# A norm clamp moved from VectorE to ScalarE, and a softmax multiply moved from GpSimd to VectorE

## The chip, the cores and the metric

The kernel runs on one core of a Trainium2 chip. A core has TensorE (matrix multiplies into PSUM), VectorE, ScalarE, GpSimd and SyncE, each with its own in-order queue; they wait for each other by semaphores. The metric is the time of one execution in microseconds (us), as the median of several runs. In the rows, PE is TensorE (PEld its weight loads), DVE is VectorE, ACT is ScalarE, POOL is GpSimd and SP is SyncE.

## The reference

Four blocks of attention and feed-forward run over x of 32 sequences x 64 tokens x 128 features. The last one, L3_ffn, is a small transformer of six layers; the change lies in it alone. Cut to what matters, one layer of it computes

```python
def l2norm(t):
    return t / jnp.maximum(jnp.linalg.norm(t, axis=-1, keepdims=True), 1e-12)

def attn_layer(x, Wqkv, qs, ksc, Wo):          # 16 heads of 64, window 32
    q, k, v = jnp.split(x @ Wqkv, 3, -1)       # then split into heads
    q = l2norm(q) * qs
    k = l2norm(k) * ksc
    q = q * cos * scale + rotate_half(q) * sin * scale
    k = k * cos * inv + rotate_half(k) * sin * inv
    out = local_attention(q, k, v)             # softmax(8 q k + mask) v
    return out @ Wo

for i in range(DEPTH):
    x = attn_layer(shift_tokens(x), Wqkv[i], q_scale[i], k_scale[i], Wo[i]) + x
    x = ffn_layer(shift_tokens(x), ln_g[i], ln_b[i], W1[i], b1[i], W2[i], b2[i]) + x
```

## The kernel before, in words

`local_transformer` works on tiles of 128 tokens (two sequences), 16 per layer and 96 in all, which the code calls units and numbers by n. Four tiles make a group of 512 tokens, on which the feed-forward part works. Each engine runs the same list of steps, n = -2 to 103; r = n modulo 4 says where in the group a step stands, and the text calls it step 0 to 3. Everything is unrolled, and the order on each engine is the order of the calls in its `step(n, r, g)`. It is a software pipeline: in step n the softmax belongs to tile n, the turning of q and k to tile n + 1, and their projection, rotation and norms to tile n + 2.

For tile n + 2, TensorE projects q into psA and k into psB (`project_qk`). ScalarE squares both (`square`, L1318). VectorE forms from PSUM the two parts of the rotation (`rotary_parts`): `straight` (L1425) and, in two instructions, `crossed` (L1428), first for q and, after the softmax sum, for k. GpSimd adds the parts (`add`, L1278). VectorE sums the squares to 16 + 16 norms per token (`sum_norms`, L1434) and clamps them at 1e-24 (L1437). ScalarE turns them into 1/norm by Ln and Exp (`norm`, L1337 and L1340), each with its own table load ahead, and GpSimd scales the rotated q and k by them (`scale_by_norm`, L1284). In the next step TensorE transposes them (`turn`, L1159): q early, k after the turn of p; each turn also waits until VectorE has read the PSUM tile that it overwrites (`parts_ready`, after `crossed`). ScalarE copies the results to qT and kT (L1324), and the scores of the next tile wait for kT.

For tile n, VectorE takes the row maximum (L1471), subtracts it (L1474), ScalarE applies exp (L1378), VectorE sums (L1485) and inverts (L1487), GpSimd multiplies p by the inverse (L1300), and TensorE transposes p (`turn_p`, L1166). On GpSimd that multiply stands ahead of the two adds:

```python
if is_unit(n):
    pool.wait_ge(*sig("inv_ready").got(n + 1))
    nc.gpsimd.tensor_tensor(v3(p[:], H), v3(p[:], H), cols(rsum[:]), ALU.mult).then_inc(sig("p_ready").sem, 1)
if is_unit(n + 2):
    add(n + 2, 0)
    add(n + 2, 1)
```

The feed-forward work of earlier groups is spread over the four steps: in steps 0 and 2 the output projection (L1177) follows the turn of k on TensorE; in step 1 the centring and the second feed-forward product (L1185, L1213) stand ahead of the turn of p, and ScalarE forms the layer norm's deviation behind `norm`; in step 3 a hidden product (L1205) follows the turn of k, and ScalarE ends with a Gelu (L1346).

Of the kernel before, what the change touches and what calls it, by code (L numbers as in the profile page):

```python
# [17 lines left out]
ALU = mybir.AluOpType  # L18
ACT = mybir.ActivationFunctionType
AX = mybir.AxisListType  # L20

P = 128
# [8 lines left out]
H, DH = 16, 64  # L31
HP = H // 2
INNER = H * DH
EXPERTS = 8
LN_EPS = 1e-5
DEPTH = 6
WINDOW = 32
FF = int(D * 4 * 2 / 3)
# [35 lines left out]
class Kernel:  # L74
# [12 lines left out]
    def sig(self, name):  # L87
        return self.signals[name]
# [431 lines left out]
def loads_common(k):  # L520

    nc, d, load = k.nc, k.dram, loader(k)
    with nc.Block() as block:

        @block.sync
        def _(sp):
            load(sp, "x", k.x[:], d["x"].rearrange("(t p) d -> p t d", p=P))
            load(sp, "x", k.ctxT[:], d["ctxT"])

        @block.scalar  # L530
        def _(act):
            for n, t in (("ident", k.ident), ("eye2", k.eye2), ("phase", k.phase), ("eps", k.eps)):
                load(act, "consts", t[:], d[n])
            load(act, "consts", k.down[:], d["down"].partition_broadcast(P))

        @block.gpsimd
        def _(pool):

            for signal in k.signals.values():
                pool.sem_inc(signal.sem, 1)  # L540

        @block.vector
        def _(dve):
            for n in ("x", "consts"):
                dve.wait_ge(k.loaded[n].sem, k.loaded[n].count)

    Signal.constants = k.loaded["consts"]
# [466 lines left out]
def local_transformer(k, out):  # L1014

    nc, x, ident, d = k.nc, k.x, k.ident, k.dram
    x2 = x[:].rearrange("p t d -> p (t d)")
    rows_out = out.rearrange("(t p) d -> p t d", p=P)
    sig = k.sig
# [1 line left out]
    UNITS, GROUPS = DEPTH * NT, DEPTH * NG  # L1021
    LAST = (DEPTH - 1) * NG

    NORM_UP = 2.0 ** 20
    scale = 8.0 * NORM_UP
    with ExitStack() as ctx:
        stored = Signal(ctx.enter_context(nc.semaphore("stored")))
# [11 lines left out]
        norm_sums, norms = sb("norm_sums", [P, 2 * H]), sb("norms", [P, 2 * H])  # L1039
# [12 lines left out]
        def is_unit(n):  # L1052
            return 0 <= n < UNITS
# [21 lines left out]
        with nc.Block() as block:  # L1075
# [197 lines left out]
            @block.gpsimd  # L1273
            def _(pool):
                def add(n, which):
                    pool.wait_ge(*sig("parts_ready").got(2 * n + which + 1))
                    pool.wait_ge(*sig("qk_scaled").got(2 * (n - 1) + which + 1))
                    nc.gpsimd.tensor_tensor(rotated[:, which, :], straight[:, which, :], crossed[:, which, :],  # L1278
                                            ALU.add).then_inc(sig("qk_rotated").sem, 1)

                def scale_by_norm(n, which):
                    pool.wait_ge(*sig("qk_rotated").got(2 * n + which + 1))
                    pool.wait_ge(*sig("qk_turned").got(2 * (n - 1) + which + 1))
                    nc.gpsimd.tensor_tensor(v3(scaled[:, which, :], H), v3(rotated[:, which, :], H),  # L1284
                                            cols(norms[:, which * H:(which + 1) * H]), ALU.mult).then_inc(
                                                sig("qk_scaled").sem, 1)

                def lay_x(n):
                    seq = SPT * (n % NT)
                    pool.wait_ge(*sig("ffn_added").got(n // TPG - NG + 1))  # L1290
                    pool.wait_ge(*sig("v_proj").got(n - RING + 1))
                    nc.gpsimd.tensor_copy(xs[:, n % RING, :].rearrange("p (b j) -> p b j", j=S),  # L1292
                                          state[:, seq:seq + SPT, 0:S]).then_inc(sig("xs_ready").sem, 1)

                def step(n, r, g):
                    if is_unit(n + 3):
                        lay_x(n + 3)
                    if is_unit(n):
                        pool.wait_ge(*sig("inv_ready").got(n + 1))
                        nc.gpsimd.tensor_tensor(v3(p[:], H), v3(p[:], H), cols(rsum[:]), ALU.mult).then_inc(  # L1300
                            sig("p_ready").sem, 1)
                    if is_unit(n + 2):
                        add(n + 2, 0)
                        add(n + 2, 1)
                        pool.wait_ge(*sig("norms_ready").got(n + 3))
                        scale_by_norm(n + 2, 0)
                        scale_by_norm(n + 2, 1)

                pool.wait_ge(k.loaded["lt_consts"].sem, k.loaded["lt_consts"].count)
                lay_x(0)  # L1310
                steps(step)

            @block.scalar
            def _(act):
# [17 lines left out]
                        sig("oT_ready").sem, 1)  # L1332

                def norm(n):
                    act.wait_ge(*sig("norms_clamped").got(n + 1))
                    act.wait_ge(*sig("qk_scaled").got(2 * n))
                    nc.scalar.activation(norms[:], norm_sums[:], ACT.Ln, scale=NORM_UP).then_inc(  # L1337
                        sig("norms_logged").sem, 1)
                    act.wait_ge(*sig("norms_logged").got(n + 1))
                    nc.scalar.activation(norms[:], norms[:], ACT.Exp, scale=-0.5).then_inc(sig("norms_ready").sem, 1)  # L1340
# [72 lines left out]
            def _(dve):  # L1413
# [18 lines left out]
                def sum_norms(n):  # L1432
                    dve.wait_ge(*sig("norms_ready").got(n))
                    nc.vector.tensor_reduce(norm_sums[:], squares[:].rearrange("p w (h e) -> p (w h) e", h=H), AX.X,  # L1434
                                            ALU.add).then_inc(sig("norms_summed").sem, 1)
                    dve.wait_ge(*sig("norms_summed").got(n + 1))
                    nc.vector.tensor_scalar(norm_sums[:], norm_sums[:], 1e-24, None, ALU.max).then_inc(  # L1437
                        sig("norms_clamped").sem, 1)

                def gate(g, m):  # L1440
                    rows = min(P, FF - m * P)
# [26 lines left out]
                def step(n, r, g):  # L1468
                    if is_unit(n):
                        dve.wait_ge(*sig("s_ready").got(n + 1))  # L1470
                        nc.vector.tensor_reduce(rmax[:], v3(psD[:], H), AX.X, ALU.max).then_inc(sig("max_ready").sem, 1)  # L1471
                        dve.wait_ge(*sig("max_ready").got(n + 1))
                        dve.wait_ge(*sig("p_turned").got(n))
                        nc.vector.tensor_tensor(v3(p[:], H), v3(psD[:], H), cols(rmax[:]), ALU.subtract).then_inc(  # L1474
                            sig("p_shifted").sem, 1)
                    if r == 2 and is_group(g - 1):
                        normalise(g - 1)
                    if r == 0 and is_group(g - 2):
                        gate(g - 2, 1)
                    if is_unit(n + 2):  # L1480
                        rotary_parts(n + 2, 0)
                    if is_unit(n):
                        dve.wait_ge(*sig("p_exp").got(n + 1))
                        dve.wait_ge(*sig("p_ready").got(n))
                        nc.vector.tensor_reduce(rsum[:], v3(p[:], H), AX.X, ALU.add).then_inc(sig("sum_ready").sem, 1)  # L1485
                        dve.wait_ge(*sig("sum_ready").got(n + 1))
                        nc.vector.reciprocal(rsum[:], rsum[:]).then_inc(sig("inv_ready").sem, 1)  # L1487
                    if is_unit(n + 2):
                        rotary_parts(n + 2, 1)
                        sum_norms(n + 2)  # L1490
                    if r == 0 and is_group(g - 2):
                        gate(g - 2, 2)
                    if r == 1 and is_group(g - 2):
                        add_ffn(g - 2)
                    if r == 2 and is_group(g - 1):
                        gate(g - 1, 0)
                    if r == 0 and is_group(g - 1):
                        add_attention(2 * (g - 1) + 1)
                    if r == 2 and is_group(g):
                        add_attention(2 * g)  # L1500
                    if r == 3 and LAST <= g - 2 < GROUPS:
                        dve.wait_ge(*sig("x_turned").got(g - 1 - LAST))
                        rows = x2[:, (g - 2 - LAST) * GRP:(g - 1 - LAST) * GRP]
                        nc.vector.tensor_tensor(rows, psC[:, 0:GRP], rows, ALU.add).then_inc(sig("rows_added").sem, 1)
# [458 lines left out]
def build(nc, dram, out):  # L1963
    with ExitStack() as ctx:
# [13 lines left out]
        k.phase = k.sb(ctx, "phase_sb", [P, 2])  # L1978
        k.eps = k.sb(ctx, "eps_sb", [P, 1])
        k.down = k.sb(ctx, "down_sb", [P, EXPERTS])  # L1980
        k.banks = [k.sb(ctx, f"bank{n}", [P, 4 * INNER]) for n in range(2)]
        k.gains = [k.sb(ctx, f"lt_gains{n}", [P, 4, DH]) for n in range(2)]
        k.rotary = k.sb(ctx, "lt_rotary", [P, 4, DH])
# [29 lines left out]
def layout(i):  # L2013
# [42 lines left out]
    a.update(local_layout(f))  # L2056
    a["down"] = np.arange(-EXPERTS, 0).astype(np.float32)
    a["eps"] = np.full((P, 1), LN_EPS, np.float32)
    return a


# [49 lines left out]
```

## Time and profile before

| what | value |
|---|---|
| median of 3 runs | 3000.81 us (2998.57 to 3002.1) |
| the profiled execution | 2998.05 us, its span 2996.2 us |
| first squaring of the last transformer | 1305.72 us after the span's start |
| TensorE busy | 2520.9 us, 84% of the span |
| VectorE busy | 2061.3 us, 69% |
| ScalarE busy | 1782.7 us, 59% |
| GpSimd busy | 1031.6 us, 34% |

A row of a timeline gives the start in us from the span's start, the duration in us, the engine, the line, the operation, output<-inputs with their shapes, how many instructions were merged into the row, and in brackets how long the engine had been idle and who ended that. A duration counts from when an instruction starts on its engine, so a wait for something other than a semaphore lies inside it. The next instruction of an engine can start slightly before the one ahead has ended.

### The profile page before, as it was taken

Reading aid. Unit: us, or ns where it says so; the run is one execution under the profiler, and the core shown is the slowest. Engines: PE = TensorE matmul, PEld = TensorE weight load, DVE = VectorE, ACT = ScalarE, POOL = GpSimd, SP = SyncE. Lnnn points to the kernel's source line nnn. Section 1 sums busy time; section 2 is a strip of 40 time slices with the busy share of each in tenths; the row PEclk is TensorE's granted clock in tenths of the full one; section 3 lists DMA queues with packets and bytes.
Section 4 is the critical chain, followed back from the end, with each engine's and each line's share of the span. In section 5 each row is a group of like instructions: output and inputs, shape, how many; then the busy total and the mean of one; then the engine's idle time right before and its main releaser. Section 6 shows DMA issues by size and latency. Waiting matters only on the chain.

```text
span 2996.2 us, 62479 instructions
## 1 busy us (share of the span) xinstructions
PE 2520.9 (84%) x25552; PEld 1710.0 (57%) x25648; DVE 2061.3 (69%) x2615; ACT 1782.7 (59%) x2161; POOL 1031.6 (34%) x625
## 2 busy tenths in 40 slices
PE   1899979976776997658899898999989989899986
PEld 1788856754555654435555555555555555555553
DVE  5899731124585334368888888888888888888882
ACT  1555533432333112347887888877888788887774
POOL 0000000000000000037566666666656666666651
PEclk8999989996887998769999999999999999999998
DMA  5000020002000000000000000100000010000000
GB/s 180 1 0 0 1 65 1 0 0 66 0 1 0 1 0 0 0 15 2 2 2 31 9 2 2 31 9 2 31 9 2 2 31 8 2 2 2 2 5 11
DMA packets 34028, 39.35 MB, mean 13 GB/s; under 512 B 7932, under 2 KB 28944, under 8 KB 32784
## 3 DMA queue, kind: packets, MB, share of 16 engines
q1 hardware_dynamic: 33088, 36.10, 3.9%
q8 instruction: 164, 2.69, 0.4%
q14 instruction: 56, 0.46, 0.1%
q10 hardware_dynamic: 720, 0.10, 0.0%
HBM read 35.15 MB, written 1.05 MB: 12 GB/s over the span
## 4 chain that ended last, share of the span: by engine, by line
PE 25%; ACT 13%; issue 10%; DVE 8%; POOL 1%; ACTq 0%; POOLq 0%; DVEq 0%
PE lt_psC L1177 5%; PE lt_psC L1205 4%; PE lt_psA L1116 3%; ACT lt_squares L1318 2%; DVE lt_crossed L1428 2%; PE lt_psC L1213 2%; ACT lt_oT L1331 2%; PE lt_psD L1166 2%; PE lt_psD L467 2%; DVE lt_norm_sums L1434 2%; DVE lt_norm_sums L1437 2%; PE lt_psD L1132 1%; PE lt_psB L1159 1%; PE lt_psB L1116 1%; ACT L1360 1%
## 5 line engine op out<-in xcount | busy, mean ns | idle before, releaser
L1278 POOL TENSOR_TENSOR lt_rotated<-lt_straight,lt_crossed 128x1024 f32<-128x1024 f32 x192 | 449.5, 2363 | 7.4 <-DVE lt_crossed L1428 7.4
L1284 POOL TENSOR_TENSOR lt_scaled<-lt_rotated,lt_norms 128x1024 f32<-128x1024 f32 x192 | 361.0, 1901 | 263.9 <-ACT lt_norms L1340 263.9
L1300 POOL TENSOR_TENSOR lt_p<-lt_p,lt_rsum 128x1024 f32<-128x1024 f32 x96 | 182.7, 1903 | 361.7 <-DVE lt_rsum L1487 361.7
L1731 DVE SCALAR_TENSOR_TENSOR x_rows<-psY,route_weights,x_rows 128x128 f32 (+1 forms) x256 | 72.1, 344 | 213.0 <-PE psY L1687 212.4
L1434 DVE TENSOR_REDUCE lt_norm_sums<-lt_squares 128x32 f32<-128x2048 f32 x96 | 218.5, 2276 | 0.0
L605 POOL COPY na_kv_u<-ctxT_sb 128x512 f32 (+1 forms) x8 | 4.9, 614 | 597.3 <-SPq L596 552.8
L1712 ACT ACTIVATE hT<-psH,w_l_b 128x512 f32<-128x512 f32 x160 | 109.6, 687 | 166.2 <-PE psH L1677 165.4
L1205 PE MATMUL lt_psC<-lt_xn,lt_w 128*128 128x512 f32 (+1 forms) x288 | 165.3, 704 | 49.7 <-ACT lt_oT L1331 37.1
L1437 DVE TENSOR_SCALAR lt_norm_sums<-lt_norm_sums 128x32 f32<-128x32 f32 x96 | 204.6, 2131 | 3.3
L1116 PE MATMUL lt_psA<-bank,lt_xs 128*128 128x512 f32 x384 | 193.8, 628 | 4.6 <-POOL lt_xs L1292 3.3
L1132 PE MATMUL lt_psD<-bank,lt_xs 128*128 128x512 f32 x384 | 183.0, 599 | 5.2 <-DVE lt_p L1474 5.2
L1116 PE MATMUL lt_psB<-bank,lt_xs 128*128 128x512 f32 x384 | 181.3, 594 | 0.4 <-issue 0.4
L1318 ACT ACTIVATE lt_squares<-lt_psA 128x1024 f32<-128x1024 f32 x96 | 97.7, 1017 | 138.5 <-PE lt_psA L1116 138.5
L1177 PE MATMUL lt_psC<-lt_oT,bank 128*128 128x256 f32 x768 | 173.8, 379 | 0.9 <-ACT lt_gl L1346 0.9
L1471 DVE TENSOR_REDUCE lt_rmax<-lt_psD 128x16 f32<-128x1024 f32 x96 | 117.6, 1225 | 82.0 <-PE lt_psD L467 82.0
L1159 PE MATMUL lt_psA<-ident_sb,lt_scaled 128*128 128x128 f32 x768 | 114.8, 297 | 63.4 <-DVE lt_crossed L1428 63.4
L1400 ACT COPY lt_pT<-lt_psD 128x1024 f32<-128x1024 f32 x96 | 97.6, 1017 | 102.1 <-PE lt_psD L1166 102.1
L1177 PEld LDWEIGHTS lt_psC<-lt_oT,bank 128*128 128x128 f32 x768 | 142.2, 190 | 19.0 <-issue 1.7
L1425 DVE TENSOR_TENSOR lt_straight<-lt_psA,lt_tables 128x1024 f32<-128x1024 f32 x96 | 117.5, 1224 | 37.8 <-ACT lt_squares L1318 37.6
L481 PEld LDWEIGHTS lt_psC<-lt_pT,lt_v 64*64 64x64 f32 x6144 | 99.2, 136 | 76.4 <-issue 76.4
L275 PE MATMUL l_psA<-l_feats,l_spread 128*128 128x128 f32 x1024 | 120.2, 279 | 21.7 <-ACT l_feats L441 21.7
L176 PE MATMUL ln_psT<-ident_sb,ln_sq 128*128 128x128 f32 x128 | 29.0, 420 | 130.0 <-DVE ln_sq L146 130.0
(286 smaller groups left out, 5990.9 us busy)
## 6 DMA issues: line engine op xcount, KB each, us to landing
bank<-in_L_Wqkv SPq DMA_DIRECT2D x6, 1536.0 KB, 8.7
l_bj<-in_boxes_row SPq DMA_DIRECT2D x1, 4096.0 KB, 11.9
bank<-in_L_Wo SPq DMA_DIRECT2D x6, 512.0 KB, 10.4
bank<-in_L_ffn_w SPq DMA_DIRECT2D x1, 2048.0 KB
lt_w<-in_L_W SPq DMA_DIRECT2D x6, 341.0 KB
w_l_W<-in_L_ffn_W SPq DMA_DIRECT2D x3, 512.0 KB, 6.3
ctxT_sb<-in_ctxT SPq DMA_DIRECT2D x1, 1024.0 KB, 9.2
w_l_w<-in_L_ffn_W SPq DMA_DIRECT2D x2, 512.0 KB
```

The lines of the kernel that those rows point to most:

```text
L275: last = nc.tensor.matmul(psA[:, h * P:(h + 1) * P], spread[:, c, 2 * h:2 * h + 2, :], feats[:, c, :], start=(c == 0), stop=(c == 3))
L1116: last = nc.tensor.matmul(ps[:, c * GRP:(c + 1) * GRP], seen_by(n), wqkv[l % 2][:, at:at + GRP], start=True, stop=True)
L1132: last = nc.tensor.matmul(psD[:, c * GRP:(c + 1) * GRP], seen_by(n), wqkv[layer_of(n) % 2][:, at:at + GRP], start=True, stop=True)
L1159: last = nc.tensor.transpose(ps[:, h * P:(h + 1) * P], scaled[:, which, h * P:(h + 1) * P], ident[:])
L1177: last = nc.tensor.matmul(psC[:, GRP:GRP + 2 * P], wo[g // NG % 2][:, h, :], oT[pair % 2][:, h, :], start=(h == 0), stop=(h == HP - 1))
L1205: last = nc.tensor.matmul(psC[0:rows, which * GRP:(which + 1) * GRP], w1[l % 2][:, at:at + rows], xn[:], start=True, stop=True)
L1278: nc.gpsimd.tensor_tensor(rotated[:, which, :], straight[:, which, :], crossed[:, which, :], ALU.add).then_inc(sig("qk_rotated").sem, 1)
L1284: nc.gpsimd.tensor_tensor(v3(scaled[:, which, :], H), v3(rotated[:, which, :], H), cols(norms[:, which * H:(which + 1) * H]), ALU.mult).th ...
L1300: nc.gpsimd.tensor_tensor(v3(p[:], H), v3(p[:], H), cols(rsum[:]), ALU.mult).then_inc(sig("p_ready").sem, 1)
L1318: nc.scalar.activation(squares[:, which, :], (psA, psB)[which][:], ACT.Square).then_inc(sig("qk_squared").sem, 1)
L1434: nc.vector.tensor_reduce(norm_sums[:], squares[:].rearrange("p w (h e) -> p (w h) e", h=H), AX.X, ALU.add).then_inc(sig("norms_summed").s ...
L1437: nc.vector.tensor_scalar(norm_sums[:], norm_sums[:], 1e-24, None, ALU.max).then_inc(sig("norms_clamped").sem, 1)
```

## The change

The clamp leaves VectorE. ScalarE now reads the unclamped sums: a Relu of 2^20 * s - 2^20 * 1e-24, and the Ln adds the same constant back as its bias, so that Ln sees 2^20 * max(s, 1e-24) as before. The two constants are a new tensor of two columns, `floor`, loaded at the start. The multiply of p by the inverse sums leaves GpSimd and stands on VectorE directly behind the reciprocal, with a wait for it.

```diff
-                    if is_unit(n):
-                        pool.wait_ge(*sig("inv_ready").got(n + 1))
-                        nc.gpsimd.tensor_tensor(v3(p[:], H), v3(p[:], H), cols(rsum[:]), ALU.mult).then_inc(
-                            sig("p_ready").sem, 1)
...
                 def norm(n):
+                    act.wait_ge(*sig("norms_summed").got(n + 1))
+                    act.wait_ge(*sig("qk_scaled").got(2 * n))
+                    nc.scalar.activation(norms[:], norm_sums[:], ACT.Relu, bias=k.floor[:, 0:1],
+                                         scale=NORM_UP).then_inc(sig("norms_clamped").sem, 1)
                     act.wait_ge(*sig("norms_clamped").got(n + 1))
-                    act.wait_ge(*sig("qk_scaled").got(2 * n))
-                    nc.scalar.activation(norms[:], norm_sums[:], ACT.Ln, scale=NORM_UP).then_inc(
+                    nc.scalar.activation(norms[:], norms[:], ACT.Ln, bias=k.floor[:, 1:2]).then_inc(
                         sig("norms_logged").sem, 1)
...
-                    dve.wait_ge(*sig("norms_summed").got(n + 1))
-                    nc.vector.tensor_scalar(norm_sums[:], norm_sums[:], 1e-24, None, ALU.max).then_inc(
-                        sig("norms_clamped").sem, 1)
...
                         nc.vector.reciprocal(rsum[:], rsum[:]).then_inc(sig("inv_ready").sem, 1)
+                        dve.wait_ge(*sig("inv_ready").got(n + 1))
+                        nc.vector.tensor_tensor(v3(p[:], H), v3(p[:], H), cols(rsum[:]), ALU.mult).then_inc(
+                            sig("p_ready").sem, 1)
...
+    a["floor"] = np.tile(np.array([[-1.0, 1.0]]) * NORM_UP * 1e-24, (P, 1)).astype(np.float32)
```

VectorE in one step of the transformer, before, from `crossed` of q to the clamp (lt_psA holds q, lt_psB holds k; the names in brackets are the semaphores that a row waits for):

```order
L1428 TENSOR_TENSOR lt_crossed<-lt_psA,lt_tables 128x16x32 x2
L1485 TENSOR_REDUCE lt_rsum<-lt_p 128x16 [waits p_ready,p_exp]
L1487 RECIPROCAL lt_rsum<-lt_rsum 128x16 [waits sum_ready]
L1425 TENSOR_TENSOR lt_straight<-lt_psB,lt_tables 128x1024 [waits qk_rotated,qk_squared]
L1428 TENSOR_TENSOR lt_crossed<-lt_psB,lt_tables 128x16x32 x2
L1434 TENSOR_REDUCE lt_norm_sums<-lt_squares 128x32 [waits norms_ready]
L1437 TENSOR_SCALAR lt_norm_sums<-lt_norm_sums 128x32 [waits norms_summed]
```

The same place now:

```order
L1428 TENSOR_TENSOR lt_crossed<-lt_psA,lt_tables 128x16x32 x2
L1482 TENSOR_REDUCE lt_rsum<-lt_p 128x16 [waits p_ready,p_exp]
L1484 RECIPROCAL lt_rsum<-lt_rsum 128x16 [waits sum_ready]
L1486 TENSOR_TENSOR lt_p<-lt_p,lt_rsum 128x1024 [waits inv_ready]
L1425 TENSOR_TENSOR lt_straight<-lt_psB,lt_tables 128x1024 [waits qk_rotated,qk_squared]
L1428 TENSOR_TENSOR lt_crossed<-lt_psB,lt_tables 128x16x32 x2
L1434 TENSOR_REDUCE lt_norm_sums<-lt_squares 128x32 [waits norms_ready]
```

A multiply over 1024 columns now stands ahead of both parts for k, and the small clamp behind the norm sums is gone.

ScalarE around the norms in step 1, before:

```order
L1400 COPY lt_pT<-lt_psD 128x1024 [waits o_ready,p_turned]
L1324 COPY lt_kT<-lt_psB 128x1024 [waits s_ready,qk_turned]
L1337 ACT_TABLE_LOAD [waits qk_scaled]
L1337 ACTIVATE lt_norms<-lt_norm_sums 128x32 [waits norms_clamped]
L1340 ACT_TABLE_LOAD
L1340 ACTIVATE lt_norms<-lt_norms 128x32 [waits norms_logged]
```

And now:

```order
L1400 COPY lt_pT<-lt_psD 128x1024 [waits o_ready,p_turned]
L1321 COPY lt_kT<-lt_psB 128x1024 [waits s_ready,qk_turned]
L1334 ACTIVATE lt_norms<-lt_norm_sums,floor_sb 128x32 [waits qk_scaled,norms_summed]
L1337 ACT_TABLE_LOAD
L1337 ACTIVATE lt_norms<-lt_norms,floor_sb 128x32 [waits norms_clamped]
L1340 ACT_TABLE_LOAD
L1340 ACTIVATE lt_norms<-lt_norms 128x32 [waits norms_logged]
```

The Relu of L1334, which waits for the norm sums, now stands ahead of the table load of L1337. The number of table loads in the program is the same, 366.

## Rows read from the trace of the kernel before

**Rows 1.** The page: busy us, share of the span, instructions of each engine

```profile
PE 2520.9 (84%) x25552; PEld 1710.0 (57%) x25648; DVE 2061.3 (69%) x2615; ACT 1782.7 (59%) x2161; POOL 1031.6 (34%) x625
```

**Rows 2.** The page's costliest groups: busy us, mean ns, then idle and releaser

```profile
L1278 POOL TENSOR_TENSOR lt_rotated<-lt_straight,lt_crossed 128x1024 f32<-128x1024 f32 x192 | 449.5, 2363 | 7.4 <-DVE lt_crossed L1428 7.4
...
L1300 POOL TENSOR_TENSOR lt_p<-lt_p,lt_rsum 128x1024 f32<-128x1024 f32 x96 | 182.7, 1903 | 361.7 <-DVE lt_rsum L1487 361.7
...
L1437 DVE TENSOR_SCALAR lt_norm_sums<-lt_norm_sums 128x32 f32<-128x32 f32 x96 | 204.6, 2131 | 3.3
```

**Rows 3.** Timeline of ScalarE (start us, us, operation): two first squarings of step 2

```profile
1422.84 1.00 ACT L1318 ACTIVATE lt_squares<-lt_psA 128x1024 f32<-128x1024 f32 x1
...
2855.93 1.00 ACT L1318 ACTIVATE lt_squares<-lt_psA 128x1024 f32<-128x1024 f32 x1
```

**Rows 4.** Timeline of VectorE in a step 3

```profile
1919.51 1.28 DVE L1428 TENSOR_TENSOR lt_crossed<-lt_psA,lt_tables 128x512 f32<-128x512 f32 x2
...
1921.95 0.25 DVE L1487 RECIPROCAL lt_rsum<-lt_rsum 128x16 f32<-128x16 f32 x1
...
1923.20 1.27 DVE L1428 TENSOR_TENSOR lt_crossed<-lt_psB,lt_tables 128x512 f32<-128x512 f32 x2
1924.39 2.28 DVE L1434 TENSOR_REDUCE lt_norm_sums<-lt_squares 128x32 f32<-128x2048 f32 x1
1926.70 2.17 DVE L1437 TENSOR_SCALAR lt_norm_sums<-lt_norm_sums 128x32 f32<-128x32 f32 x1
```

**Rows 5.** Timeline of GpSimd in the same step 3

```profile
1922.29 1.90 POOL L1300 TENSOR_TENSOR lt_p<-lt_p,lt_rsum 128x1024 f32<-128x1024 f32 x1 [3.65 <-DVE lt_rsum L1487]
1924.15 4.68 POOL L1278 TENSOR_TENSOR lt_rotated<-lt_straight,lt_crossed 128x1024 f32<-128x1024 f32 x2
```

**Rows 6.** Timeline of TensorE in the same step 3: turn of p, of k

```profile
1924.33 1.06 PE L1166 MATMUL lt_psD<-ident_sb,lt_p 128*128 128x128 f32 x8 [1.51 <-POOL lt_p L1300]
1925.23 1.04 PE L1159 MATMUL lt_psB<-ident_sb,lt_scaled 128*128 128x128 f32 x8
```

**Rows 7.** Timeline of ScalarE in the same step 3

```profile
1925.43 1.02 ACT L1400 COPY lt_pT<-lt_psD 128x1024 f32<-128x1024 f32 x1 [1.56 <-PE lt_psD L1166]
1926.34 1.02 ACT L1324 COPY lt_kT<-lt_psB 128x1024 f32<-128x1024 f32 x1
1927.38 1.28 ACT L1337 ACT_TABLE_LOAD   x1
1928.90 0.23 ACT L1337 ACTIVATE lt_norms<-lt_norm_sums 128x32 f32<-128x32 f32 x1 [0.24 <-DVE lt_norm_sums L1437]
```

**Rows 8.** First attention: VectorE and GpSimd timelines; then line L256 (min/median/max ns)

```profile
359.62 1.23 DVE L403 TENSOR_TENSOR l_p<-l_p,l_rsum 128x1024 f32<-128x1024 f32 x1
...
359.92 1.08 POOL L256 COPY l_ctx_u<-ctxT_sb 128x128 f32<-128x128 f32 x1 [18.62 <-PE l_psB L298]
...
L256 POOL COPY l_ctx_u<-ctxT_sb x16: 290/293/1082, 42.2 to 359.9; 128x128 f32 x13, 128x128 f32<-128x128 f32 x3
```

**Rows 9.** Timeline of VectorE: crossed of q in steps 2, 0 and 1

```profile
1902.37 1.28 DVE L1428 TENSOR_TENSOR lt_crossed<-lt_psA,lt_tables 128x512 f32<-128x512 f32 x2
...
1934.76 1.28 DVE L1428 TENSOR_TENSOR lt_crossed<-lt_psA,lt_tables 128x512 f32<-128x512 f32 x2
...
1951.56 1.28 DVE L1428 TENSOR_TENSOR lt_crossed<-lt_psA,lt_tables 128x512 f32<-128x512 f32 x2
```

**Rows 10.** Timeline of TensorE: turn of k in steps 2, 0 and 1

```profile
1909.35 1.04 PE L1159 MATMUL lt_psB<-ident_sb,lt_scaled 128*128 128x128 f32 x8
...
1941.39 1.04 PE L1159 MATMUL lt_psB<-ident_sb,lt_scaled 128*128 128x128 f32 x8
...
1959.39 1.04 PE L1159 MATMUL lt_psB<-ident_sb,lt_scaled 128*128 128x128 f32 x8
```

**Rows 11.** Timelines while filling: crossed of q on VectorE, turn of k on TensorE

```profile
1348.55 1.28 DVE L1428 TENSOR_TENSOR lt_crossed<-lt_psA,lt_tables 128x512 f32<-128x512 f32 x2
...
1354.27 1.04 PE L1159 MATMUL lt_psB<-ident_sb,lt_scaled 128*128 128x128 f32 x8
```

More of the change, by code:

```diff
@@ L35 @@
 LN_EPS = 1e-5
+NORM_UP = 2.0 ** 20
 DEPTH = 6
@@ L531, in _ @@
         def _(act):
-            for n, t in (("ident", k.ident), ("eye2", k.eye2), ("phase", k.phase), ("eps", k.eps)):
+            for n, t in (("ident", k.ident), ("eye2", k.eye2), ("phase", k.phase), ("eps", k.eps),
+                         ("floor", k.floor)):
                 load(act, "consts", t[:], d[n])
@@ L1022, in local_transformer @@
     LAST = (DEPTH - 1) * NG
-    NORM_UP = 2.0 ** 20
     scale = 8.0 * NORM_UP
@@ L1980, in build @@
         k.down = k.sb(ctx, "down_sb", [P, EXPERTS])
+        k.floor = k.sb(ctx, "floor_sb", [P, 2])
         k.banks = [k.sb(ctx, f"bank{n}", [P, 4 * INNER]) for n in range(2)]
```

## Prediction

> **What bounds the kernel now.** I read the page first: TensorE, VectorE and ScalarE are busy 84%, 69% and 59% of the span, GpSimd 34% [rows 1]. No engine is full, so the end is set by a chain that changes engines, and totals of busy time will not price the change. In the page's costliest groups the two edited operations stand out: the clamp L1437 is 96 VectorE instructions of 2.131 us for only 32 columns, the multiply L1300 is 96 GpSimd instructions of 1.903 us [rows 2]. Next, the timeline of ScalarE by the first squaring of each step: from the tile where a group of four steps first runs whole to the last such place lie 21 groups in 2855.93 - 1422.84 = 1433.09 us, 68.24 us each [rows 3]. The change acts in every one of them alike, so I walk one group, around 1900 to 1968 us, step by step (step = remainder of the tile number by 4).
>
> Step 3 is the telling one. VectorE [rows 4]: `crossed` of q ends at 1919.51 + 1.28 = 1920.79, the reciprocal at 1922.20, `crossed` of k at 1924.47, the norm sums at 1926.67, then the clamp until 1928.87. GpSimd multiplies p from 1922.29 (0.09 behind the reciprocal) to 1924.19, then adds twice until 1928.83 [rows 5]. TensorE waits 1.51 us for p, turns it at 1924.33 (0.14 behind GpSimd), and turns k at 1925.23 [rows 6]. ScalarE copies kT until 1927.36, loads the logarithm's table meanwhile until 1928.66, and starts Ln at 1928.90, 0.24 us of it waiting for the clamp [rows 7]. So here the clamp ends last, and the table load hides behind it.
>
> Why does a clamp of 32 columns take 2.17 us? It ends at 1928.87, 0.04 behind GpSimd's second add [rows 4, 5]: it waits for that add. A second place shows that the two engines exclude each other the other way round: while VectorE ran its own p times 1/sum (the same operation and shape, in the first attention) from 359.62 to 360.85, a GpSimd copy that took 0.290 to 0.293 us at best and in the median took 1.08, ending 0.15 behind VectorE [rows 8]. I take from this that the moved multiply and a GpSimd add cannot run at once, and that whoever started first finishes. That a multiply on VectorE waits for an add on GpSimd is inferred: each half has a row, the pair itself has none.
>
> The Trainium skill, page "SBUF — State Buffer", section "Who interferes with whom", says that a VectorE instruction with two SBUF inputs contends with a GpSimd instruction that reads SBUF, and that the earlier one keeps the other out for its whole length. By that rule the multiply waits as below, and rows 8 agree with it; without the rule the sum would be that of the first rival.
>
> **The change, part by part.** (a) The clamp leaves VectorE: 2.17 us per tile behind the norm sums. (b) The multiply leaves GpSimd, so the add for q no longer queues behind it: it starts 0.09 behind `crossed` of q, at 1920.88 in step 3, and runs 2.363 us [rows 2, 4, 5], to 1923.24. (c) The multiply enters VectorE behind the reciprocal, ready at 1922.23. Unhindered it costs 1.23 us [rows 8]. But the add is under way, so it waits until 1923.24. How much of it is left then: at most all of it and a 0.03 us handover (1.26); at least 1.02, since the clamp was done 0.04 behind the add where the like-sized reciprocal takes 0.25 [rows 4, 5], so 0.21 was run ahead. I take 1.08, by the nearest row, the copy: 0.15 of its 0.29 was left, 0.14 had run ahead [rows 8]. The multiply ends at 1924.32. It thus occupies VectorE from 1922.23 for 2.09 us, as long as the clamp that was removed: VectorE gains nothing, and the wait has moved from behind `crossed` of k to ahead of it. Queued behind it are `straight` and `crossed` of k and the norm sums, for which TensorE, GpSimd and ScalarE wait.
>
> In general `crossed` of k now ends 0.09 + 2.36 + 1.08 + 2.27 = 5.80 us after `crossed` of q (2.27 from the end of what stands before `straight` of k to the end of `crossed` of k, as in [rows 4]), where it was 3.68. TensorE's turn of k waits for that, plus 0.14. p itself is ready about when it was (1924.32 against 1924.19).
>
> (d) ScalarE gets a Relu of 128x32; I price it like the Ln of that shape, 0.23 [rows 7]. It waits for the norm sums, and the Ln's table load now stands behind it in the queue. No table load is added. What is queued behind Relu is Ln, Exp, in step 3 the Gelu and then the next squaring; GpSimd's scaling waits for Exp. (e) One more constant of two columns is loaded at the start, beside the first weights: nothing; if that did not cover it, one small transfer once, within the 2 us that I allow for the filling.
>
> Now each step's shift:
> Step 3: turn of k at 1920.79 + 5.94 = 1926.73 instead of 1925.23, +1.50. It takes 1.04 [rows 6] and the kT copy follows 0.05 later, ending at 1928.84. The norm sums end 2.20 behind `crossed` of k, at 1928.79. Relu 1928.82 to 1929.05, table load of 1.28 to 1930.35, Ln at 1930.36 instead of 1928.90: **+1.46**.
> Step 0: `crossed` of q ends at 1936.04, turn of k at 1941.98 instead of 1941.39 [rows 9, 10]: **+0.59**; the output projection queued behind it on TensorE leads to the next tile.
> Step 1: 1952.84 + 5.94 = 1958.78, ahead of 1959.39, where TensorE arrives anyway [rows 9, 10]. The turn is not delayed; only Relu enters ScalarE's chain behind the kT copy. Operations there start 0.11 before the one ahead ends (pT to kT [rows 7]), so it costs 0.23 - 0.11, about **+0.13**.
> Step 2: 1903.65 + 5.94 = 1909.59 instead of 1909.35 [rows 9, 10]: **+0.24**.
> One group: 2.42; 21 groups: 50.8. While the pipeline fills, five tiles wait like 1349.83 + 5.94 = 1355.77 instead of 1354.27 [rows 11]: 7.5. For the three steps ahead of them, where table load and Relu are newly exposed, I estimate 2 (0 to 4). Behind the last whole group one step each of 2, 0 and 1: 1.0; its step 3 is led by other work. Sum **+61.3 us**. The profiled execution took 2998.05, hence 3059.4; it lies 2.8 below the median of 3000.81, so I forecast **3062**.
>
> Bounds: the multiply's rest of 1.02 or 1.26 in place of 1.08 moves three steps of 21 groups and six others, 69 places: -4 to +12. Relu at 0.15 or 0.30 moves about 48 places, -4 to +3. With 2 us either way for the filling, the forecast's own range is 3050 to 3078.
>
> **Rivals.** First, no holding: the multiply runs at once, 1922.23 to 1923.46. For it: no row shows this pair. Then the turn of k in step 3 comes at 1923.46 + 2.27 + 0.14 = 1925.87, +0.64; the norm sums end at 1927.93, Relu is over at 1928.19, the load at 1929.49, Ln at 1929.50, +0.60; steps 0 and 2 are not delayed, step 1 keeps +0.13. 0.73 x 21 + 5 x 0.64 + 2 = 20: **3021**.
>
> Second, on the other side: VectorE's saving reaches the end. 204.6 us of clamp go and 96 x 1.23 = 118 come [rows 2, 8], and TensorE's 1.51 us for p shrink [rows 6]. The point from which it decides is step 3: if nothing holds the multiply and the table load runs ahead of Relu's wait, Ln starts with Relu's end at 1928.20, 0.70 earlier. In 21 groups and five tiles that is 18 us, **2983**. Against it: the load stands behind Relu in the queue, and rows 8 speak for holding; both would have to fail.
>
> The Trainium skill, page "GPSIMD Engine Reference", section "Engine selection", sends an elementwise multiply to VectorE, with GpSimd about half as fast for two inputs. Rows 2 and 8 show 1.90 against 1.23 us; by the rule alone the second rival is what one would expect.
>
> Third, the effects cancel: a hold that ends well before GpSimd's recorded end, and a cheaper Relu, leave it within 0.2%. Nothing in the rows favours it.
>
> **How the numbers follow.** Holding 0.81 (3062), no holding 0.12 (3021), the saving reaches the end 0.04 (2983), cancelled 0.03 (3001). 0.2% (6 us) is about what a measurement of this kernel can tell from no change; holding and no holding both lie beyond it: faster 0.04, same 0.03, slower 0.93. Holding alone leaves about 3 in 10 outside its own 3050 to 3078, since its sum rests on one walked group; to cover 8 in 10 the range reaches down to the no-holding case: 3016 to 3078.
>
> **What would show it.** Each multiply on VectorE should take about 2.1 us, not 1.23, and end about 1.1 us behind GpSimd's first add. The turn of k should wait for VectorE in steps 3, 0 and 2, not in step 1. In step 3 the Ln's table load should start after Relu, not right behind the kT copy, and the group should measure 70.7 us. A multiply of 1.23 us beside a running add would make the forecast wrong by 40 us; a group below 68.24 would overthrow the walk.

## The result, and the profile after

| | before | after |
|---|---|---|
| median | 3000.1 us (2998.57 to 3002.1) | **3104.93 us** (3104.05 to 3107.62, 4 runs) |
| profiled execution, its span | 2998.05, 2996.2 us | 3104.45, 3102.6 us |
| TensorE's clock, mean over the span | 0.929 | 0.918 |

The changed kernel takes 1.035 times as long (95% interval 1.0339 to 1.0364). The forecast was 3062, and the range ended at 3078: the direction held, the time lies 43 us above.

The page of the kernel after, busy time by engine:

```profile
PE 2579.1 (83%) x25648; PEld 1729.3 (56%) x25648; DVE 2058.1 (66%) x2615; ACT 1823.1 (59%) x2257; POOL 857.9 (28%) x529
```

GpSimd lost 174 us of work against [rows 1], ScalarE gained 40, and VectorE, which gave away a clamp of 32 columns and took a multiply of 1024, is as busy as before to 3 us. The costliest groups of the same page say why (busy us, mean ns of one, then idle time and what ended it):

```profile
L1279 POOL TENSOR_TENSOR lt_rotated<-lt_straight,lt_crossed 128x1024 f32<-128x1024 f32 x192 | 454.0, 2365 | 539.7 <-DVE lt_crossed L1428 539.7
...
L1206 PE MATMUL lt_psC<-lt_xn,lt_w 128*128 128x512 f32 (+1 forms) x288 | 187.1, 785 | 47.5 <-ACT lt_oT L1328 34.2
...
L1486 DVE TENSOR_TENSOR lt_p<-lt_p,lt_rsum 128x1024 f32<-128x1024 f32 x96 | 197.1, 2053 | 3.3
...
L1160 PE MATMUL lt_psB<-ident_sb,lt_scaled 128*128 128x128 f32 x768 | 116.7, 302 | 50.6 <-DVE lt_crossed L1428 50.2
```

The multiply takes 2.05 us in the mean, not the 1.23 of the same operation in [rows 8]. The last row is the turn of k: before, TensorE stood idle for VectorE ahead of it for 0.4 us in the whole kernel; now for 50.

Now step 3 of the group at 1945.43 us. VectorE (start, us, operation):

```profile
1965.08 1.28 DVE L1428 TENSOR_TENSOR lt_crossed<-lt_psA,lt_tables 128x512 f32<-128x512 f32 x2
...
1967.52 0.25 DVE L1484 RECIPROCAL lt_rsum<-lt_rsum 128x16 f32<-128x16 f32 x1
1967.80 2.08 DVE L1486 TENSOR_TENSOR lt_p<-lt_p,lt_rsum 128x1024 f32<-128x1024 f32 x1
1969.80 1.21 DVE L1425 TENSOR_TENSOR lt_straight<-lt_psB,lt_tables 128x1024 f32<-128x1024 f32 x1
1970.94 1.27 DVE L1428 TENSOR_TENSOR lt_crossed<-lt_psB,lt_tables 128x512 f32<-128x512 f32 x2
1972.13 2.27 DVE L1434 TENSOR_REDUCE lt_norm_sums<-lt_squares 128x32 f32<-128x2048 f32 x1
```

GpSimd in the same step:

```profile
1966.44 2.36 POOL L1279 TENSOR_TENSOR lt_rotated<-lt_straight,lt_crossed 128x1024 f32<-128x1024 f32 x1 [1.90 <-DVE lt_crossed L1428]
1972.29 2.36 POOL L1279 TENSOR_TENSOR lt_rotated<-lt_straight,lt_crossed 128x1024 f32<-128x1024 f32 x1 [3.49 <-DVE lt_crossed L1428]
```

The add for q starts 0.08 behind `crossed` of q (1966.36), well ahead of the multiply, and ends at 1968.80. The multiply ends at 1969.88, 1.08 behind it. `crossed` of k ends at 1972.21, and TensorE, which was through with p at 1971.09, waits for it. Its turns of k, by step (2, 3, 0, 1):

```profile
1954.89 1.07 PE L1160 MATMUL lt_psB<-ident_sb,lt_scaled 128*128 128x128 f32 x8 [0.18 <-DVE lt_crossed L1428]
...
1972.36 1.06 PE L1160 MATMUL lt_psB<-ident_sb,lt_scaled 128*128 128x128 f32 x8 [1.26 <-DVE lt_crossed L1428]
...
1989.29 1.06 PE L1160 MATMUL lt_psB<-ident_sb,lt_scaled 128*128 128x128 f32 x8 [0.47 <-DVE lt_crossed L1428]
...
2007.32 1.04 PE L1160 MATMUL lt_psB<-ident_sb,lt_scaled 128*128 128x128 f32 x8
```

ScalarE's chain to the norms in that step 3:

```profile
1973.46 1.02 ACT L1321 COPY lt_kT<-lt_psB 128x1024 f32<-128x1024 f32 x1 [1.31 <-PE lt_psB L1160]
1974.44 0.32 ACT L1334 ACTIVATE lt_norms<-lt_norm_sums,floor_sb 128x32 f32<-128x32 f32 x1
1974.78 1.28 ACT L1337 ACT_TABLE_LOAD   x1
1976.07 0.32 ACT L1337 ACTIVATE lt_norms<-lt_norms,floor_sb 128x32 f32<-128x32 f32 x1
```

The load of the logarithm's table now starts behind Relu, with nothing beside it, where in [rows 7] it ran while VectorE clamped. Either trace shows 406 table loads in one execution; the figure of 366 given with the change stands in no trace, but the number is the same before and after.

**Where the 106 us lie.** The spans of the two profiled executions lie 106.4 us apart, the medians 104.8. First squarings of step 2, as in [rows 3], after:

```profile
1438.29 1.01 ACT L1315 ACTIVATE lt_squares<-lt_psA 128x1024 f32<-128x1024 f32 x1
...
2962.52 1.01 ACT L1315 ACTIVATE lt_squares<-lt_psA 128x1024 f32<-128x1024 f32 x1
```

Up to the first whole group 15.45 us were lost (1438.29 against 1422.84); in the 21 groups 1524.23 - 1433.09 = 91.14; behind the last one nothing (140.1 against 140.3 to the end of the span). A group takes 72.58 us in the mean. But unlike before, groups are not alike: the shortest takes 71.26, the longest 73.70. Steps 0 and 1 are the same in all of them to 0.13 us; steps 2 and 3 differ. The stretches between first squarings show what differs (us; busy us and instructions of five engines; granted clock; DMA share; GB/s). Before, step 2 and step 3 of the group at 1900.19:

```profile
1900.19:1917.32 17.13, 14.37 (x179) 10.28 (x180) 14.46 (x16) 13.22 (x17) 9.44 (x6) 0.90 0.00 1
1917.32:1932.57 15.25, 13.69 (x173) 8.07 (x173) 13.47 (x13) 12.71 (x15) 9.68 (x6) 1.00 0.01 2
```

After, step 2 and step 3 of the group at 1872.08, and of that at 1945.43:

```profile
1872.08:1889.86 17.78, 14.36 (x179) 9.91 (x172) 14.77 (x17) 13.53 (x17) 7.32 (x5) 0.90 0.01 2
1889.86:1908.44 18.58, 15.67 (x171) 9.04 (x170) 12.86 (x13) 13.24 (x16) 8.99 (x6) 0.82 0.00 1
...
1945.43:1962.88 17.45, 14.32 (x179) 10.08 (x172) 14.44 (x16) 13.71 (x17) 7.29 (x5) 0.90 0.00 1
1962.88:1979.83 16.95, 14.05 (x174) 8.17 (x173) 13.45 (x13) 13.21 (x15) 8.20 (x5) 1.00 0.01 3
```

Step 3 with the same work takes 16.95 us at a granted clock of 1.00 throughout and 18.58 at a mean of 0.82. The clock stands at 1.2 or 2.4 GHz, so 0.82 means that it was at the lower for part of the step. Before, none of the 21 steps 3 fell below 1.00, but each of the 21 steps 2 had a mean of 0.90. What was slow in step 3 are the products behind the second of TensorE's two waits; here are both steps 3 (the turn of k of the second, 1.06 us, stands above):

```profile
1897.02 1.06 PE L1167 MATMUL lt_psD<-ident_sb,lt_p 128*128 128x128 f32 x8 [1.64 <-DVE lt_p L1486]
1899.35 1.94 PE L1160 MATMUL lt_psB<-ident_sb,lt_scaled 128*128 128x128 f32 x8 [1.27 <-DVE lt_crossed L1428]
1901.08 3.62 PE L1206 MATMUL lt_psC<-lt_xn,lt_w 128*128 128x512 f32 x4
...
1970.03 1.06 PE L1167 MATMUL lt_psD<-ident_sb,lt_p 128*128 128x128 f32 x8 [1.64 <-DVE lt_p L1486]
...
1973.26 1.88 PE L1206 MATMUL lt_psC<-lt_xn,lt_w 128*128 128x512 f32 x4
```

The turn of k takes 1.94 instead of 1.06, the hidden product 3.62 instead of 1.88. So the loss is, in us: the walk itself, by the shortest group, 21 x (71.26 - 68.24) = 63.4; the clock, 21 x (72.58 - 71.26) = 27.7; the filling 15.4; the tail -0.2; 106.4 by sum and by span but for rounding. The clock's 27.7 is only what it costs beyond before: the shortest group too has a step 2 at 0.90. Of it 16 lie in step 3, 11 in step 2 and 1 in step 0.

### The profile page after: what moved, and what is told of

It reads as the page before. It is cut to its first block, busy times and chain, and to the rows that moved or that the text cites. A ratio compares the mean times of both kernels' runs of the same rounds, so it can differ in the third digit from the quotient of the medians.

```text
span 3102.6 us, 62576 instructions
## 1 busy us (share of the span) xinstructions
PE 2579.1 (83%) x25648; PEld 1729.3 (56%) x25648; DVE 2058.1 (66%) x2615; ACT 1823.1 (59%) x2257; POOL 857.9 (28%) x529
## 4 chain that ended last, share of the span: by engine, by line
PE 25%; DVE 11%; ACT 11%; issue 10%; ACTq 0%; DVEq 0%; POOL 0%; POOLq 0%
PE lt_psC L1178 5%; DVE lt_crossed L1428 5%; PE lt_psA L1117 3%; PE lt_psC L1206 3%; PE lt_psB L1160 3%; DVE lt_straight L1425 3%; ACT lt_squares L1315 2%; PE lt_psD L468 2%; DVE lt_rsum L1482 2%; PE lt_psC L1214 2%; ACT L1337 2%; PE lt_psD L1167 1%; PE lt_psD L1133 1%; PE lt_psB L1117 1%; ACT lt_oT L1328 1%
## 5 line engine op out<-in xcount | busy, mean ns | idle before, releaser
L1206 PE MATMUL lt_psC<-lt_xn,lt_w 128*128 128x512 f32 (+1 forms) x288 | 187.1, 785 | 47.5 <-ACT lt_oT L1328 34.2
L1486 DVE TENSOR_TENSOR lt_p<-lt_p,lt_rsum 128x1024 f32<-128x1024 f32 x96 | 197.1, 2053 | 3.3
L1160 PE MATMUL lt_psA<-ident_sb,lt_scaled 128*128 128x128 f32 x768 | 108.2, 286 | 69.5 <-DVE lt_crossed L1428 69.5
L1160 PE MATMUL lt_psB<-ident_sb,lt_scaled 128*128 128x128 f32 x768 | 116.7, 302 | 50.6 <-DVE lt_crossed L1428 50.2
L1167 PEld LDWEIGHTS lt_psD<-ident_sb,lt_p 128*128 128x128 f32 x768 | 94.6, 148 | 95.5 <-issue 95.4
L1167 PE MATMUL lt_psD<-ident_sb,lt_p 128*128 128x128 f32 x768 | 106.9, 285 | 44.7 <-DVE lt_p L1486 44.7
```

The source lines that it names most:

```text
L1160: last = nc.tensor.transpose(ps[:, h * P:(h + 1) * P], scaled[:, which, h * P:(h + 1) * P], ident[:])
L1167: last = nc.tensor.transpose(psD[:, h * P:(h + 1) * P], p[:, h * P:(h + 1) * P], ident[:])
L1206: last = nc.tensor.matmul(psC[0:rows, which * GRP:(which + 1) * GRP], w1[l % 2][:, at:at + rows], xn[:], start=True, stop=True)
L1486: nc.vector.tensor_tensor(v3(p[:], H), v3(p[:], H), cols(rsum[:]), ALU.mult).then_inc(sig("p_ready").sem, 1)
```

## The experiments

Theory A says that the loss is the multiply held by GpSimd's add, with a smaller part from Relu and the table load on ScalarE, and (after the result) that TensorE's added wait costs clock. Its rivals: B, it is the clamp on ScalarE; M, the multiply costs VectorE its time whether it is held or not. Every step length below is the distance between first squarings on ScalarE; ratios are against the kernel before, which took 2999.4 us when it was run beside them.

**One half alone: the multiply on VectorE, the clamp left where it was.**

```diff
+                        dve.wait_ge(*sig("inv_ready").got(n + 1))
+                        nc.vector.tensor_tensor(v3(p[:], H), v3(p[:], H), cols(rsum[:]), ALU.mult).then_inc(
+                            sig("p_ready").sem, 1)
```

> Only the multiply moves to VectorE; the clamp stays there. Theory A (the multiply waits on VectorE for GpSimd's add and delays the turn of k; the exposed table load and a lower TensorE clock come on top): each multiply takes about 2.08 us, the turn of k in step 3 comes 1.5 us later, the table load runs beside the clamp again; 44 us from the steps, 8 from the filling and 15 to 30 from the clock: 3068 to 3082. Theory B (ScalarE's longer chain with Relu is the main cost): below 3030.

Measured: 3095.54 us, 1.032 (1.0303 to 1.0337). The multiply's row among the costliest groups, and two steps 3 of this kernel:

```profile
L1485 DVE TENSOR_TENSOR lt_p<-lt_p,lt_rsum 128x1024 f32<-128x1024 f32 x96 | 197.8, 2060 | 3.3
```

```profile
1890.76:1908.18 17.42, 14.52 (x171) 8.56 (x170) 13.09 (x14) 12.92 (x14) 8.15 (x6) 0.90 0.01 2
1962.31:1978.89 16.58, 13.67 (x173) 8.02 (x172) 13.71 (x14) 12.82 (x14) 7.83 (x5) 1.00 0.01 2
```

The multiply alone brings 96 of the 105 us; B falls. It also lies 13 us above the expected range, and again the clock is there: step 3 is 16.58 in two groups with a full clock, and 17.42 or a little more in all others.

**The other half alone: the clamp on ScalarE, the multiply left on GpSimd.**

```diff
+                    nc.scalar.activation(norms[:], norm_sums[:], ACT.Relu, bias=k.floor[:, 0:1],
+                                         scale=NORM_UP).then_inc(sig("norms_clamped").sem, 1)
...
-                    nc.vector.tensor_scalar(norm_sums[:], norm_sums[:], 1e-24, None, ALU.max).then_inc(
-                        sig("norms_clamped").sem, 1)
```

> Only the clamp moves to ScalarE; the multiply stays on GpSimd. Theory A: in step 3 Relu starts behind the kT copy and Ln starts about where it did, since the clamp's wait is gone from VectorE; step 1 grows by 0.3 (Relu and Ln now 0.32 each); 0.4 us a group, 3003 to 3013. Theory B: most of the 105 us, over 3050.

Measured: 3001.33 us, 1.0006 (0.9996 to 1.0016): the same. Steps 2, 3, 0 and 1 take 16.72, 15.34, 16.79 and 19.41 us in a group (before: 17.12, 15.26, 16.79, 19.09). Step 1 loses 0.32 and step 3 0.08, and a step 2 shorter by 0.40 pays for them. Why step 2 is shorter was not isolated (its mean clock is 0.90 here as before), so that the two come out equal is in part luck; the time is 2 us below the expected range. The two halves add up to 98 of the 105 us; the rest comes only with both. ScalarE's three steps to the norms, Relu, Ln and Exp, all of 128x32:

```profile
L1338 ACT ACTIVATE lt_norms<-lt_norm_sums,floor_sb 128x32 f32<-128x32 f32 x96 | 32.0, 334 | 4.7 <-DVE lt_norm_sums L1438 4.7
L1341 ACT ACTIVATE lt_norms<-lt_norms,floor_sb 128x32 f32<-128x32 f32 x96 | 30.9, 322 | 1.2
...
L1344 ACT ACTIVATE lt_norms<-lt_norms 128x32 f32<-128x32 f32 x96 | 22.0, 229 | 1.1
```

The two that read their bias from `floor_sb` take 0.32 to 0.33 us; Exp without it takes 0.23, as Ln did before [rows 7].

**The hold taken away: the changed kernel, with GpSimd's first add waiting until the multiply is done.**

```diff
+                        if is_unit(n):
+                            pool.wait_ge(*sig("p_ready").got(n + 1))
                         add(n + 2, 0)
```

> The changed kernel, but GpSimd's add for q waits until the multiply of p is done, so that nothing holds the multiply. Theory A: multiplies of 1.23 us, the turn of k in step 3 0.7 us later than in the kernel before instead of 1.65, step 3 at 16.0, steps 0 and 2 as before, step 1 at 19.4: 3022 to 3035. Rival M (the place of the multiply ahead of the parts for k is what costs, held or not): 3080 or more.

Measured: 3041.83 us, 1.0141 (1.0124 to 1.0158). The multiply and the adds in the groups by line:

```profile
L1488 DVE TENSOR_TENSOR lt_p<-lt_p,lt_rsum 128x1024 f32<-128x1024 f32 x96 | 117.6, 1225 | 3.3
...
L1279 POOL TENSOR_TENSOR lt_rotated<-lt_straight,lt_crossed 128x1024 f32<-128x1024 f32 x192 | 450.7, 2365 | 459.6 <-DVE lt_p L1488 452.1 <-DVE lt_crossed L1430 7.4
```

A single added wait on GpSimd makes the kernel 63 us faster: with no add under way the multiply takes 1.225 us, and step 3 takes 16.10 (in three of the 21 groups 16.8 to 16.9) instead of 16.95 to 18.7. So of the 105 us, 63 are the hold with what follows from it, its share of the clock included. M would have left at least 3080, so it falls as the main cause. The time is 7 us above the expected range. Of the 42 us that remain, 28 lie in the groups, 24 of them as 0.84 in step 3 and 0.31 in step 1, and 13 in the filling (first whole group at 1435.48 us). The run with the clamp alone has Relu ahead of the table load too, and lost 0.32 in step 1 but only 0.08 in step 3. So most of the 0.84 needs the multiply on VectorE as well: unhindered, it still brings the turn of k 8.62 us behind the first squaring of step 3, where it was 7.91. To that extent M stands.

**The clock alone: the changed kernel, with TensorE kept working in step 3 while it waits for p.** Three matmuls of 128x512 stand ahead of the turn of p; they write where the hidden product of the same step writes anew.

```diff
+                    if r == 3 and is_group(g - 1) and g - 2 < LAST:
...
+                        for which in (0, 1, 1):
+                            at = which * FF + P
+                            nc.tensor.matmul(psC[:, which * GRP:(which + 1) * GRP], w1[(g - 1) // NG % 2][:, at:at + P],
+                                             xn[:], start=True, stop=True)
```

> The changed kernel with three more matmuls of 128x512 on TensorE in step 3, ahead of the turn of p, where TensorE waits 1.64 us; their results are overwritten by the same products later. If the extra waits lowered TensorE's clock: no groups of 73.4 us are left, all near 71.3, 3074 to 3085. If the clock has nothing to do with the waits, or the groups of 73.4 us come from elsewhere: 3100 to 3115.

Measured: 3089.05 us, 1.0303 (1.0286 to 1.032), 16 us faster than the changed kernel with more work in it. A step 3 and a step 2:

```profile
1959.76:1976.71 16.95, 16.71 (x180) 9.31 (x179) 13.44 (x13) 13.20 (x16) 8.21 (x5) 1.00 0.01 2
2013.57:2031.86 18.29, 15.63 (x179) 11.09 (x172) 14.44 (x16) 13.63 (x18) 7.32 (x5) 0.81 0.00 1
```

Every step 3 now has a clock of 1.00 and takes 16.95, the shortest that it took after. The useful work and the other engines' chain are unchanged, so the difference is the clock. The 21 groups take 2945.86 - 1440.58 = 1505.28 us, 19 less than after. Of these 19, 16 are all that the clock had cost in step 3, and 3 came back in steps 2 and 0. The other 8.8 of the 27.7 (1505.28 - 21 x 71.26) stand in step 2, which still falls to 0.81 in every second group and then takes 18.29 instead of 17.45. That is why the time stays above the expected 3074 to 3085. Step 2 was not filled.

**The table load taken out of the chain.** In the next three kernels ScalarE computes the logarithm of one column ahead of the copy of pT in steps 3 and 1, where it waits for TensorE anyway, so that the table is there when the norms' Ln comes. The result of that column is used by nothing.

```diff
+        early = sb("early", [P, 1])
...
+                    if r % 2 and is_unit(n + 2):
+                        nc.scalar.activation(early[:], k.eps[:, 0:1], ACT.Ln)
```

First with the clamp alone on ScalarE, the multiply on GpSimd:

> The clamp on ScalarE, the multiply on GpSimd, and in steps 1 and 3 a Ln of one column ahead of the pT copy, so that the logarithm's table is loaded while ScalarE waits for the turn of p. If the table load behind Relu is exposed in both steps: Ln follows Relu at once, step 3 falls from 15.34 to about 14.2 (then the projection of q on TensorE ends last), step 1 from 19.41 to about 18.1; 2.4 us a group, 2940 to 2965, faster than both kernels. If other waits end these steps: 2993 to 3003.

Then the kernel before with nothing but this:

> The kernel before with the same early Ln of one column. Step 3: no gain, since Ln there waits for the clamp and not for the table. Step 1: the load is exposed behind the kT copy, 19.09 falls to about 17.8. 21 times 1.28 is 27 us: 2968 to 2980. If the clamp's hold does not bind in step 3, that step falls too: below 2960.

And the changed kernel with it:

> The changed kernel with the same early Ln. If of the two late arrivals in step 3 (the turn of k behind the held multiply, the table load behind Relu) the load is the one that ends last: step 3 from 16.95 to about 15.7, step 1 from 19.41 to 18.1, 3045 to 3065. If the late turn of k alone carries the step: step 3 stays near 17, only step 1 falls, 3075 to 3085. TensorE's clock may move either by 15 us.

| kernel with the early table | median, us | ratio (95%) | step 3 | step 1 |
|---|---|---|---|---|
| clamp on ScalarE, multiply on GpSimd | **2940.10** | 0.980 (0.9783 to 0.9816) | 14.15 | 18.12 |
| before | 2965.00 | 0.9889 (0.9872 to 0.9905) | 15.26 | 17.68 |
| after | 3044.39 | 1.0147 (1.013 to 1.0164) | 15.74, in some groups 17.42 | 18.12 |

Step 3 of the first of them, on ScalarE:

```profile
1906.27 1.28 ACT L1403 ACT_TABLE_LOAD   x1
1907.57 0.20 ACT L1403 ACTIVATE lt_early<-eps_sb 128x1 f32<-128x1 f32 x1
1907.81 1.01 ACT L1407 COPY lt_pT<-lt_psD 128x1024 f32<-128x1024 f32 x1
1908.72 1.02 ACT L1326 COPY lt_kT<-lt_psB 128x1024 f32<-128x1024 f32 x1
1909.63 0.33 ACT L1339 ACTIVATE lt_norms<-lt_norm_sums,floor_sb 128x32 f32<-128x32 f32 x1
1909.99 0.32 ACT L1342 ACTIVATE lt_norms<-lt_norms,floor_sb 128x32 f32<-128x32 f32 x1
```

And of the changed kernel with the early table:

```profile
1952.21 1.01 ACT L1403 COPY lt_pT<-lt_psD 128x1024 f32<-128x1024 f32 x1 [0.17 <-PE lt_psD L1168]
1954.54 1.01 ACT L1322 COPY lt_kT<-lt_psB 128x1024 f32<-128x1024 f32 x1 [1.32 <-PE lt_psB L1161]
1955.52 0.32 ACT L1335 ACTIVATE lt_norms<-lt_norm_sums,floor_sb 128x32 f32<-128x32 f32 x1
1955.87 0.32 ACT L1338 ACTIVATE lt_norms<-lt_norms,floor_sb 128x32 f32<-128x32 f32 x1
```

Ln now starts 0.03 us behind Relu, where it was 1.31. In the changed kernel step 3 gets 1.21 us shorter (16.95 to 15.74) and step 1 1.29 (19.41 to 18.12): the exposed load was at the end of both chains. What is left in the last fence is the wait of 1.32 us for the turn of k; the first has none, and its step 3 is 1.59 shorter.

Of the three times, the first lies in its expected range, the second 3 us below its own, the third 0.6 us below. The 17.42 of the third kernel stands in 8 of its 21 groups.

In the kernel before, an early table does nothing in step 3 (15.26 either way), because there the clamp ends last. Of its gain of 34 us, step 1 gives 30 (19.09 to 17.68). But step 2, which holds no early table, gets shorter as well, and the expectation had not seen that. Two steps 2 of this kernel:

```profile
2021.00:2037.09 16.09, 14.34 (x182) 9.95 (x182) 14.47 (x16) 13.22 (x16) 9.44 (x6) 1.00 0.01 2
...
2086.82:2104.61 17.79, 16.04 (x182) 10.58 (x182) 14.80 (x17) 13.22 (x17) 9.44 (x6) 0.90 0.01 3
```

In 18 of the 21 groups step 2 runs at a clock of 1.00 and takes 16.10, where the kernel before had 0.90 and about 17.1 in all of them. So the kernel before was itself paying about 1 us a group for the clock, in a step that the walk took as given. (In three groups step 0 falls to 0.91 instead and takes 18.49.)

With the clamp on ScalarE and the table early, step 3 falls to 14.15. That is the part of the change that pays: 2940 against 2965, and 2% below the kernel before. Step 1, where no clamp ended last, loses 0.44 by it (18.12 against 17.68), which is Relu and the longer Ln. Of these kernels the first is the fastest, and it beats both.

## Why the direction was right, and which step failed

**The multiply is held by the add: right.** Forecast 2.09 us on VectorE, ending 1.08 behind the add; measured 2.08 and 1.08. The kernel with the late add shows that the add is the cause. The first rival, no holding (3021), is fallen. By the rule of the Trainium skill, "SBUF — State Buffer", section "Who interferes with whom", which the prediction weighed, the first of the two keeps the other out. The rows agree: the mean is 2.053 us beside the add and 1.225 without it, and only about 0.15 us of the multiply had run when the add ended.

**VectorE gains nothing: right** (2061.3 and 2058.1 us busy). The second rival, by which its saving would reach the end, is fallen for this kernel. Its two conditions, a load that runs ahead of Relu and no delay of k, are met in the version with the early table and the multiply on GpSimd, and there step 3 does get shorter than before, 14.15 against 15.26. The Trainium skill's "GPSIMD Engine Reference", section "Engine selection", sends such a multiply to VectorE, with GpSimd about half as fast. For the single instruction the rows agree in direction, 1.225 us against 1.903, a factor of 1.55. The kernel is another matter: even unhindered, in the version with the late add, the multiply on VectorE was part of a kernel that lost 1.4%.

**The turn of k waits in steps 3, 0 and 2, not in step 1: right in the group above**, with 1.26, 0.47 and 0.18 us. In step 3 it comes 6.00 behind `crossed` of q (1972.36 - 1966.36), forecast 5.94. In step 2 the wait shows in only 8 of the 21 groups; in the others TensorE itself comes later still. That step 2 came out near its +0.24 is luck: the turn of k from which that was counted (1909.35) stands in a step whose clock was at 0.90. Where every step 2 is at 1.00, in the changed kernel with the early table, the wait there is 1.15 to 1.27:

```profile
1935.97 1.06 PE L1161 MATMUL lt_psB<-ident_sb,lt_scaled 128*128 128x128 f32 x8 [1.17 <-DVE lt_crossed L1431]
```

**The table load behind Relu: right**, and the last experiments show that it counts.

**The sum: wrong, 61 us forecast, 106 found.** By its terms, in us:

| term | forecast | found | what failed |
|---|---|---|---|
| 21 groups, as walked | 50.8 | 63.4 | mainly Relu and Ln, priced at 0.23 each (8 of the 12.6) |
| TensorE's clock in those groups | no term | 27.7 | left as it was before |
| filling | 7.5 + 2 | 15.4 | mis-sized |
| behind the last group | 1.0 | -0.2 | |

The step that failed most is the one that isn't there. The prediction named the wait for k that the change adds on TensorE, and priced what follows as if every product behind it took its duration of before ("It takes 1.04"). In the groups with a fallen clock it takes 1.94, and the hidden product behind it 3.62 instead of 1.88. Filling the wait in step 3 gave 19 us of the 27.7 back, 16 of them in step 3 itself, which shows this part; the rest, in step 2, rests on the granted clock in the windows, and no run took it away from the changed kernel by itself. The Trainium skill's "TensorE: Matmul & The Clock Gate", section "HAM oscillation — how this bites in real kernels", describes it for waits on DMAs: the work behind a wait starts at the lower clock. The rows here agree in 13 of the 21 steps 3, for waits on VectorE; in the other 8 the same waits went without it.

The walked steps (shortest group; forecast in brackets): step 3 +1.70 (1.46), step 0 +0.67 (0.59), step 1 +0.32 (0.13), step 2 +0.33 (0.24). In steps 3 and 1 most of the difference is 0.19 = 0.10 + 0.09, by which the Relu and the Ln with a bias from memory are longer than the 0.23 of [rows 7]. Prediction and bound (0.15 to 0.30) took the price from an instruction that had no such operand. That the Ln got one too was in the diff, and was not priced at all. The Trainium skill's "ScalarE: Activation LUTs", section "What ACT_TABLE_LOAD costs", gives about 93 ns for each such operand; the rows give 322 - 229 = 93.

In the filling, the steps that took 13.75 and 15.89 us before now take 16.6 to 17.4 and 17.5, that is 1.6 to 3.7 more, where 1.50 was forecast for each. The granted clock from 1330 to 1440 us fell from 0.96 to 0.91. Two of the steps after:

```profile
1350.45:1367.88 17.43, 13.43 (x167) 8.43 (x166) 12.60 (x13) 11.27 (x14) 8.47 (x6) 0.80 0.00 1
1367.88:1385.35 17.47, 14.57 (x183) 9.94 (x182) 13.69 (x15) 11.33 (x14) 9.58 (x7) 1.00 0.00 1
```

The second, at a clock of 1.00, lost 1.6, near the forecast; the first, at 0.80, lost 3.7. By these rows most of the 5.9 us too much stands where the clock fell, but no run took it away there. (Another 0.8 of the 15.4 was lost ahead of the transformer, whose first squaring comes at 1306.51 instead of 1305.72.)

**The range** ended at 3078 because its upper bound came from the multiply's rest, Relu and 2 us for the filling: all terms of the sum, none for what the sum had held fixed. A bound for the clock, the turn of k and the hidden product at the lower level in each of 21 steps 3, would have been, by the durations found here, 21 x (0.88 + 1.74) = 55 us.

**Open:** why the clock falls in one step 2 and not in the next, and what a filled step 2 would give. Why, in the changed kernel, it falls in 13 of the 21 steps 3 and not in the others, with the same waits ahead.

## What to carry to other kernels

Before an elementwise operation with two inputs in SBUF goes from GpSimd to VectorE, look at what GpSimd will then do earlier: here the add that had queued behind the multiply ran instead beside it and held it for 0.83 us in the mean, at the one place where the next product waited. A wait that a change adds on TensorE is priced together with the clock of what runs behind it, and a step taken as the measure is first looked at for its own clock. And when a small operation is put ahead of a ScalarE function whose table is loaded late, load the table in an earlier wait: that alone was worth 34 us to the kernel before, and with it the neutral half of this change made a gain of 2%, 25 us beyond the table's own.

## What the runs showed of the hardware that was not expected

- Three extra matmuls in each step 3 made the kernel 16 us faster: step 3 keeps a granted clock of 1.00 (16.95 us) where it had fallen in 13 of 21 groups, to 0.82 at the lowest (18.58 us).
- A step that nobody touched can get its clock back: with step 1 shorter by 1.41 us, the next step 2 went from a clock of 0.90 (17.12 us) to 1.00 (16.10 us) in 18 of 21 groups of the kernel before.
- A bias read from SBUF costs a small ScalarE function 0.09 us (128x32: 0.322 against 0.229).
- A table load costs its 1.28 us and hardly more: the function behind it starts 0.01 us after its end (1974.78 + 1.28 = 1976.06, Ln at 1976.07).
- Held by an add, a multiply of 1.225 us had 1.08 left when the add ended, as the copy of [rows 8] suggested: by that about 0.15 of it had run ahead.
